# Inverse roots of the norms of x and y on ScalarE instead of GpSimd, with all orders and banks rewritten

**Profile.** The page is one execution under the profiler, slowest core; times in us unless marked ns, Lnnn a source line. Parts: engine busy times, 40 slices in busy tenths (PEclk is TensorE's granted clock), DMA queues, the critical chain, the costliest instruction groups (busy, mean ns, idle before and its releaser), DMA issues.

```text
span 361.3 us, 9942 instructions; the slowest of 8 cores (359.2 to 361.3 us)
## 1 busy us (share of the span) xinstructions
PE 334.3 (93%) x3544; PEld 274.0 (76%) x3544; DVE 308.9 (86%) x1063; ACT 266.8 (74%) x563; POOL 259.0 (72%) x410
## 2 busy tenths in 40 slices
PE   0698999999999999999788889999999999999995
PEld 0467788898888888877566567788888888888874
DVE  3869998889897887798799999998969999986554
ACT  3548678888785979679779997888848997685551
POOL 5598898998778777565237877978868778994420
PEclk9969999999999999999999999999999999999999
DMA  6971200000202101000000301100101111200001
GB/s 158 308 203 31 63 17 17 0 2 9 55 2 61 30 11 38 17 2 1 2 15 15 93 2 29 34 15 18 31 3 31 29 31 33 45 17 5 2 0 58
DMA packets 8865, 13.84 MB, mean 38 GB/s; under 512 B 1264, under 2 KB 3952, under 8 KB 8816
## 3 DMA queue, kind: packets, MB, share of 16 engines
q1 hardware_dynamic: 8816, 13.21, 14.4%
HBM read 5.23 MB, written 0.52 MB: 16 GB/s over the span
## 4 chain that ended last, share of the span: by engine, by line
PE 76%; DVE 15%; ACT 3%; issue 3%; DMA 1%; POOL 1%; SPq 0%; DVEq 0%; ACTq 0%
PE banks L536 21%; PE banks L621 10%; PE banks L585 8%; PE banks L601 7%; PE banks L562 7%; PE banks L512 6%; PE banks L514 5%; PE banks L513 5%; PE banks L637 5%; DVE ss L1002 2%; DVE S L1013 2%; DVE rsin L995 2%; DVE rot L995 2%; DMA small<-in_small 1%; DVE yn L1167 1%
## 5 line engine op out<-in xcount | busy, mean ns | idle before, releaser
L900 POOL TENSOR_TENSOR rot<-rot,rsin 128x512 f32<-128x512 f32 x64 | 81.5, 1281 | 5.4 <-DVE rsin L995 5.2
L1013 DVE CUSTOM_DVE_ANT_0 S<-banks,cst,rn 128x128 f32<-128x128 f32 x256 | 72.8, 346 | 11.2 <-PE banks L563 9.2
L926 POOL TENSOR_TENSOR S<-S,mn 128x512 f32<-128x512 f32 x64 | 66.2, 1040 | 14.4 <-DVE mn L1013 14.1
L512 PE MATMUL banks<-wqkv_hi,hT 128*128 128x512 f32 x96 | 44.8, 467 | 6.6 <-POOL hT_lo L893 4.0
L753 ACT ACTIVATE PT<-banks 128x512 f32<-128x512 f32 x64 | 37.5, 599 | 15.1 <-PE banks L536 14.9
L995 DVE TENSOR_TENSOR rot<-banks,rope 128x512 f32<-128x512 f32 x64 | 43.6, 682 | 4.9 <-ACT sq L717 4.5
L717 ACT ACTIVATE sq<-banks 128x512 f32<-128x512 f32 x64 | 36.7, 598 | 13.8 <-PE banks L514 8.3
L621 PE MATMUL banks<-mT,w 128*128 128x256 f32 (+1 forms) x192 | 44.8, 383 | 0.5 <-ACT mT L696 0.5
L995 DVE TENSOR_TENSOR rsin<-banks,rope 128x512 f32<-128x512 f32 x64 | 43.5, 680 | 0.0
L702 ACT ACT_TABLE_LOAD x30 | 38.5, 1283 | 3.4 <-POOL Va L888 2.9
L513 PE MATMUL banks<-wqkv_hi,hT_lo 128*128 128x512 f32 x96 | 39.4, 410 | 0.0
(11 more groups left out here) (133 smaller groups left out, 798.0 us busy)
## 6 DMA issues: line engine op xcount, KB each, us to landing
Va<-Vb SPq DMA_DIRECT2D x56, 130.0 KB, 2.3
w_in<-in_wqkv SPq DMA_DIRECT2D x3, 256.0 KB, 6.0
w_in<-in_wqkv SPq DMA_DIRECT2D x1, 768.0 KB, 7.0
w<-in_w SPq DMA_DIRECT2D x2, 341.0 KB, 7.5
xs<-in_x SPq DMA_DIRECT2D x4, 128.0 KB, 7.4
wo<-in_wo SPq DMA_DIRECT2D x1, 512.0 KB, 6.6
rope<-in_consts SPq DMA_DIRECT2D x1, 512.0 KB, 10.4
out<-xs SPq DMA_DIRECT2D x4, 128.0 KB, 1.8
```

The source lines that it names most:

```text
L512: pe.matmul(o, hi, wqkv_hi[:, u.layer, cols], start=True, stop=False)
L900: pool.tensor_tensor(c4[:, heads], c4[:, heads], s4[:, heads, 1::-1, :], ALU.add).then_inc(po_add, 1)
L926: pool.tensor_tensor(s4, s4, least, ALU.subtract).then_inc(po_S, 1)
L1013: m = dve.tensor_tensor_reduce(S[:, u.par, half, h % 4, :], banks[bank_of("scores", u.n, e)][:, P * j:P * (j + 1)], mask, rn[:, u.n % 4, h ...
```

**Timings so far.**

| quantity | before |
|---|---|
| median of 3 runs | 362.75 us (361.88 to 363.16) |
| profiled execution, own time | 363.05 us |
| its span, slowest core (cores: 359.2 to 361.3) | 361.3 us |
| TensorE matmul busy | 334.3 us (93%) |
| VectorE busy | 308.9 us (86%) |
| ScalarE busy | 266.8 us (74%), 38.5 us of it in 30 table loads |
| GpSimd busy | 259.0 us (72%) |
| granted TensorE clock, mean of the cores | 0.989 to 0.999 |

**Computes.**

```python
# x: (16, 512, 128) float32
x = x + 0.5 * _L0_ffn_ref(_layernorm(x, axis=-1), ...)
x = x + _L0_attn_ref(_layernorm(x, axis=-1), ...)
x = x + 0.5 * _L0_ffn_ref(_layernorm(x, axis=-1), ...)

# inside _L0_ffn_ref, for each of 2 layers
q, k, v = split(shift_token(x) @ wqkv)
q, k = rotary_xpos(l2norm(q) * qs, l2norm(k) * ksc)
x = x + local_attention(q, k, v) @ wo
h = layer_norm(shift_token(x)) @ w1 + b1
a, g = jnp.split(h, 2, axis=-1)
x = x + (a * gelu(g)) @ w2 + b2

# inside _L0_attn_ref
a = jnp.exp(-8.0 * gate_a * softplus(a_param))
normed_x = x * gate_x * sqrt(clip(1.0 - exp(2.0 * log_a), 1e-07))
p_prefix = clip(shifted cumprod(a, axis=1), 1e-07)
h = p_prefix * cumsum(normed_x / p_prefix, axis=1)
```

**Patch.** The 12 steps `x_std` (4) and `y_std` (8), an addition and a power by -0.5 on GpSimd for each, go. The steps `x_root` and `y_root` on ScalarE take their place: a logarithm with the small constant as its bias, then an exponential with scale -0.5. The power on GpSimd for the norm in the middle of the block (`inverse_std`, 16 times) stays. VectorE waits for ScalarE's semaphore instead of GpSimd's. The number and the kind of all other instructions stay the same, but nearly every place in the lists of the engines and nearly every bank is new.

```diff
+        eps_col = sb("eps_col", [P, 1])
+        ylv = sb("ylv", [P, 2 * TPS, SEQS])
+        xlv = sb("xlv", [P, TPS, SEQS])
...
+            def inverse_root(k, logs, roots, mean_var, log_done, done):
+                tables(LOG_EXP)
+                act.activation(logs, mean_var[:, :, 1], ACT.Ln, bias=eps_col[:]).then_inc(log_done, 1)
+                act_once.wait_ge(log_done, k + 1)
+                act.activation(roots, logs, ACT.Exp, scale=-0.5).then_inc(done, 1)
+
+            def x_root(p):
+                act_once.wait_ge(dv_xag, p.ended + 1)
+                inverse_root(p.ended, xlv[:, p.ended], xrs[:, p.ended], xmv[:, p.ended], ac_xlv, ac_xrs)
+
+            def y_root(p):
+                act_once.wait_ge(dv_yag, p.begun + 1)
+                inverse_root(p.begun, ylv[:, p.begun], yrs[:, p.begun], ymv[:, p.begun], ac_ylv, ac_yrs)
...
+            pool.memset(eps_col[:], EPS)
...
-            def inverse_stds(k, mean_var, roots, ve, rs_done):
-                pool.tensor_scalar(mean_var[:, :, 1], mean_var[:, :, 1], EPS, None, ALU.add).then_inc(ve, 1)
-                pool_once.wait_ge(ve, k + 1)
-                pool.tensor_tensor(roots, mean_var[:, :, 1], half_neg[:], ALU.pow).then_inc(rs_done, 1)
-            def x_std(p):
-                pool_once.wait_ge(dv_xag, p.ended + 1)
-                inverse_stds(p.ended, xmv[:, p.ended], xrs[:, p.ended], po_xve, po_xrs)
-
-            def y_std(p):
-                pool_once.wait_ge(dv_yag, p.begun + 1)
-                inverse_stds(p.begun, ymv[:, p.begun], yrs[:, p.begun], po_yve, po_yrs)
...
             def x_norm(p):
-                dve_once.wait_ge(po_xrs, p.ended + 1)
+                dve_once.wait_ge(ac_xrs, p.ended + 1)
...
             def y_norm(p):
-                dve_once.wait_ge(po_yrs, p.begun + 1)
+                dve_once.wait_ge(ac_yrs, p.begun + 1)
```

Of the tables, the lines of the changed steps and of two steps around them:

```diff
-    BETWEEN: dict(x_std="125 134 138 150"),
-    NORMS: dict(y_std="0 6 7 13 137 141 161 171"),
...
+         x_root="153 171 188 210"),
+         y_root="0 9 15 24 181 197 222 242"),
...
-         gate_tanh="156 172 189 210",
+         gate_tanh="161 178 199 220",
...
-    NORMS: dict(copy_y0="2 10 16 30 177 194 223 235"),
+    NORMS: dict(copy_y0="3 13 18 29 185 202 233 249",
...
-    NORMS: dict(y_stats="0 7 10 13 179 203 232 254",
+    NORMS: dict(y_stats="0 9 13 19 180 202 230 254",
```

More of the change, by code:

```diff
@@ L35 @@
 PE_AT = {
[L36 to L61, removed]
+    UNIT: dict(qk="1 2 12 15 26 29 45 58 79 82 100 111 127 133 152 169 212 219 224 236 252 265 271 281 288 318 321 334 "
+            "340 347 360 372",
+         values="4 6 8 14 18 22 33 50 84 86 104 115 130 151 157 168 213 222 225 228 254 255 268 286 293 325 327 337 "
+                "356 365 376 387",
+         turn_q="3 11 21 27 41 53 63 68 88 90 118 128 136 160 170 187 223 226 243 250 259 282 287 300 307 324 338 "
+                "345 349 361 366 389",
+         turn_k="7 19 28 36 48 59 69 85 92 103 119 132 142 161 167 191 227 231 247 256 274 280 294 301 320 330 341 "
+                "354 362 375 383 388",
+         scores="10 23 31 38 56 65 74 95 96 108 126 134 147 164 174 194 230 234 249 261 277 291 296 305 323 333 346 "
+                "357 371 378 392 393",
+         probs_0="16 30 39 46 66 72 91 102 112 116 138 144 156 171 188 198 235 238 258 266 283 297 308 311 336 344 "
+                 "359 367 384 395 397 405",
+         probs_1="20 34 40 51 70 73 94 105 113 120 143 148 165 177 190 202 237 241 260 270 284 299 309 312 343 348 "
+                 "364 373 386 396 399 406",
+         times_v0="24 32 43 54 75 77 97 109 122 124 145 153 172 180 192 204 239 244 263 272 289 303 313 315 350 352 "
+                  "369 379 390 401 403 408",
+         times_v1="25 37 44 55 76 78 98 110 123 125 146 154 173 181 193 205 240 245 264 273 290 304 314 316 351 353 "
+                  "370 380 391 402 404 409",
+         turn_o="35 42 49 57 80 83 107 114 129 135 149 158 178 183 203 208 246 248 269 276 298 306 319 322 355 358 "
+                "382 385 400 407 413 414"),
@@ L62 @@
+    PAIR: dict(out_proj="47 61 87 117 139 162 185 209 253 278 310 328 363 394 410 417",
+         mid="52 64 93 121 141 166 189 211 257 285 317 331 368 398 415 420",
+         norm_T="60 71 99 131 150 176 195 216 267 292 326 335 374 411 418 424",
+         hidden="62 81 101 137 155 179 197 217 275 295 329 339 377 416 421 425",
+         down="67 89 106 140 159 184 201 218 279 302 332 342 381 419 423 427"),
+    BETWEEN: dict(x_T="175 196 210 229",
          gates="182 199 215 232",
-         back="200 214 235 252"),
@@ L64 @@
-    NORMS: dict(y0_T="0 4 11 19 207 220 247 261"),
+         back="200 214 233 251"),
+    NORMS: dict(y0_T="0 5 9 17 206 221 242 262"),
     ONCE: dict(bias_of_w1="13"),
-    LAST: dict(turn_x="169 190 206 222 421 424 426 428")}
+    LAST: dict(turn_x="163 186 207 220 412 422 426 428")}
 ACT_AT = {
[L68 to L88, removed]
-         gate_tanh="156 172 189 210",
[L90 to L94, removed]
@@ L95 @@
-    NORMS: dict(copy_y0="2 10 16 30 177 194 223 235"),
-    ONCE: dict(round_wq="0",
-         round_wk="4",
[L98 to L102, removed]
-POOL_AT = {
[L104 to L119, removed]
-    BETWEEN: dict(x_std="125 134 138 150"),
-    NORMS: dict(y_std="0 6 7 13 137 141 161 171"),
[L122 to L125, removed]
@@ L126 @@
-DVE_AT = {
[L127 to L140, removed]
-    PAIR: dict(residual="50 62 81 105 122 138 160 194 256 278 299 312 342 363 374 378",
-         mid_stats="52 67 85 106 124 141 161 196 259 281 300 316 344 367 375 379",
-         mid_aggr="54 68 86 109 125 142 162 197 260 282 304 317 345 369 376 380",
-         gated="63 79 94 120 135 153 176 207 273 290 314 324 354 377 381 386",
-         result="66 84 96 123 137 159 181 210 276 293 318 328 358 383 385 388"),
-    BETWEEN: dict(x_stats="147 165 187 215",
-         x_aggr="149 167 188 217",
-         x_norm="151 172 193 221",
-         one_less="163 186 218 238",
-         sums_of_gate="157 189 209 233",
-         floor="158 191 211 236",
-         gated_x="166 190 208 241",
-         weigh_2="171 195 222 246",
-         sums="175 198 224 248",
-         state="177 199 227 250",
-         x2="178 201 230 252",
-         weigh="169 192 220 243"),
-    NORMS: dict(y_stats="0 7 10 13 179 203 232 254",
-         y_aggr="1 9 12 16 180 204 234 255",
-         y_norm="2 14 20 24 182 206 240 258"),
@@ new lines @@
+    UNIT: dict(squares="7 11 20 27 37 42 53 63 79 81 97 106 118 122 140 151 193 201 208 223 240 252 259 265 274 293 297 "
+                 "309 315 322 331 341",
+         values="12 17 21 26 30 33 43 59 86 88 105 110 123 139 147 150 195 209 214 217 241 246 257 270 277 300 302 "
+                "312 328 337 345 352",
+         norms="8 23 32 40 52 55 65 69 84 93 101 114 125 134 144 163 204 211 226 236 254 260 264 276 290 301 306 "
+               "319 324 333 339 347",
+         copy_q="10 19 35 38 50 60 68 74 87 89 112 119 129 145 152 168 207 218 232 238 245 268 272 282 288 299 313 "
+                "321 325 334 338 354",
+         copy_k="16 31 39 45 56 64 72 85 90 99 115 120 130 146 149 170 213 219 234 243 261 269 278 284 295 305 316 "
+                "326 332 344 350 353",
+         exps_0="28 41 48 54 70 76 91 100 107 111 128 133 142 155 167 179 221 228 244 253 267 280 286 291 310 318 "
+                "330 336 349 356 358 361",
+         exps_1="34 44 49 58 75 77 92 103 108 113 131 136 148 158 169 180 225 229 247 258 271 283 287 292 317 323 "
+                "335 343 351 357 359 362",
+         copy_out="46 51 57 62 82 83 102 109 121 126 137 143 160 162 183 186 237 239 255 263 281 285 294 298 327 "
+                  "329 348 355 360 363 366 367"),
@@ new lines @@
+    PAIR: dict(hi="5 14 22 36 73 94 104 132 190 203 235 251 266 289 308 320",
+         mid_norm="61 71 95 117 135 154 172 194 250 273 296 307 340 364 369 372",
+         copy_norm="66 78 96 124 138 157 174 196 256 275 303 311 342 365 370 373",
+         gelu="67 80 98 127 141 159 176 198 262 279 304 314 346 368 371 374"),
+    BETWEEN: dict(copy_x="156 177 191 216",
+         gate_tanh="161 178 199 220",
+         decays="165 182 200 224",
+         multiplier="175 187 205 230",
+         prefixes="164 189 206 231",
+         keep_x="166 173 192 215",
+         keep_x2="184 212 227 248",
+         x_root="153 171 188 210"),
@@ new lines @@
+    NORMS: dict(copy_y0="3 13 18 29 185 202 233 249",
+         y_root="0 9 15 24 181 197 222 242"),
+    ONCE: dict(round_wq="1",
+         round_wk="4",
+         round_wv="6",
+         round_next="25",
+         half_bias="116",
+         exp_of_a="2",
+         gain_of_w1="47")}
+POOL_AT = {
+    UNIT: dict(rotate_q="3 10 18 22 33 41 47 54 64 68 80 89 95 108 114 121 133 140 144 154 160 171 175 181 193 202 205 "
+                  "214 219 227 235 243",
+         rotate_k="6 13 20 26 35 43 49 59 65 69 85 90 97 109 116 122 134 141 148 157 162 172 176 189 199 203 208 "
+                  "218 222 233 242 248",
```

(84 more changed lines are left out.)

**Predicted.** TensorE was taken to bound the kernel away from start, end and recurrence, and VectorE's list the recurrence. 362.75 - 0.8 (start) - 0.5 (recurrence's shorter roots) + 0.4 (ScalarE's new work) gave about 361.8 us, range 359.5 to 364.3 us.

**Outcome.** Run time stayed within half a per cent, down by 0.37%.

The changed kernel takes 361.63 us at the median of its runs, beside 362.97 us for the kernel before in the same runs. The ratio is 0.9963, with a 95% interval of 0.9952 to 0.9974: faster by 0.37%, some 1.3 us.

What follows compares the result with a forecast made beforehand.

Steps and rivals of the forecast that it cites:

- faster: Whole kernel: faster by over 0.3%, chance 0.45, against 0.30 for within 0.3% and 0.25 for slower.
- The shorter root takes some 0.8 us off the start: At the start, 0.53 us and a short handoff replace a pair in the chain for 1.51 us; some 0.8 us go.
- The new orders and banks are priced at nothing on the mean: New orders and banks: no gain or loss on the mean, with a spread of about 2 us.
- The recurrence gives little, as VectorE bounds it, and ScalarE's new work takes as much back: Recurrence, 160 to 220 us: shorter roots give 0 to 1 us; ScalarE's 4.2 us of new work takes back 0 to 1.
- The strongest way to the other side: Recurrence: roots wait behind evictions and a table load, VectorE stands still; 8 steps at 0.3 us more give 365 us.
- The durations: Root steps: 12 pairs add about 6.3 us to ScalarE; a norm comes about 0.9 us sooner where nothing else holds it.
- No new table load: ScalarE's lists: each new step stands where the logarithm and exponential table is already loaded, so 30 loads as before.

**Why the prediction was right, and where its reasons weren't.**

**Forecast and outcome.** 361.8 us was forecast, with "faster" as the likeliest case; 361.63 us was measured, a ratio of 0.9963 (0.9952 to 0.9974). The sum had three terms: 0.8 us gained at the start by a shorter root, 0.1 us in the recurrence, and nothing on the mean for the new orders and banks. The total was right; its first and last terms were not. That they made up for each other is luck: a gain counted for the shorter root, which it doesn't give by itself, stood where the gain of the new opening was counted at nothing.

**The main cause.** The gain is that of the newly ordered opening, and it holds only with the third root of y off GpSimd. With the changed kernel's first 50 us and all the rest as before, the kernel took 0.9951 of the time of before, the whole gain. With the four roots of that opening put back on GpSimd it took 1.0066. With the third root alone put back it took 1.01, and with the other three put back and the third on ScalarE 0.9954. The new order makes the third statistics 2.1 us later on VectorE (they end at 19.0 us instead of 16.9) and starts their normalisation 1.8 us sooner (at 21.2 instead of 23.0 us). Before, the power was done at 18.6 us and had 4.4 us to spare. In the new order, placed behind the second `hT_lo` (a GpSimd step for which TensorE's next matmuls wait), it ends at 22.6 us, VectorE stands for 1.35 us, and the normalisation behind the wait takes 1.61 instead of 0.67 us; placed ahead of that `hT_lo`, with the 11 other roots also on GpSimd, the fourth unit still ended 0.9 us later than before. Up to the end of the fourth unit VectorE's waits came to 3.2 us before, 1.4 us in the changed kernel, and 4.9 us in the new opening with power; its normalisations ran longer than their shortest time by 1.3, 0.1 and 1.1 us; and the fourth unit ended 1.9 us earlier and 2.0 us later than before in the last two. Which of the exchanged places in the opening make this loss smaller was not taken apart.

**"The shorter root takes some 0.8 us off the start" (the step that failed).** The prediction read from the chain of waits that an addition and a power held the end for 1.51 us there, and put 0.53 us in their place. In the lists of before, with the first four roots on ScalarE alone, the kernel took 363.31 us, a ratio of 1.0018 (1.0009 to 1.0028): slower, if anything. The two pieces stood in the chain one after another, but with nearly no wait behind them: VectorE stood for that root for only 0.4 us. With these roots on ScalarE VectorE's waits up to the fourth unit did fall, from 3.2 to 1.2 us, but its normalisations took 2.4 us more. Most of that is the pair that reads the third root. It took 1.70 and 1.31 us instead of 0.34 us each, beside two GpSimd operations on two inputs of 768 and 512 elements per partition that begin 0.7 us sooner once GpSimd has no roots to make. Here a piece of the chain was no measure of what its removal gives.

**"The new orders and banks are priced at nothing on the mean" (failed too).** The new opening, with its roots on ScalarE, was the gain: the fourth unit ends 1.4 us earlier with the lists of before behind it, and 1.9 us in the changed kernel. It can't be priced apart from the root. With GpSimd's power in all 12 places the new lists took 370.96 us, a ratio of 1.021.

**"The recurrence gives little, as VectorE bounds it, and ScalarE's new work takes as much back" (held).** From the fourth unit at 60 us to the last at 338 us the lead went from 1.9 to 1.8 us. In between single units swing by more than 1 us. The new lists and the 8 roots there gained, together, nothing that can be measured: behind the opening of before they took 364.30 us, a ratio of 1.0031, with 0.7 us of it lost where the two halves of the lists meet. How much the shorter roots gave there and how much ScalarE took back was not measured apart.

**"The strongest way to the other side is roots that wait in ScalarE's crowded list" (near to what other lists show).** With all 12 roots on ScalarE in the lists of before the kernel took 369.57 us, a ratio of 1.0169, and 5.7 us of the loss arose in the recurrence, where VectorE waited 3.2 us for ScalarE's gelu, up to 1.9 us at once, and only 1.0 us for a root: the roots themselves were less late than what stood behind them in ScalarE's list. The 365 us that the prediction gave was too low a price for these lists. The new lists of the changed kernel keep clear of it: the longest wait of VectorE for ScalarE from 160 to 215 us is 0.9 us, for a root.

**The durations.** 12 pairs on ScalarE were put at 6.3 us and took 5.9 us (2.3 + 1.6 + 1.2 + 0.8); GpSimd's busy time fell by 11.6 us. The 0.78 us that the prediction read for the addition was the longest one; the 8 additions of y took 0.29 us on the mean and those of x 0.22 us. So a root came about 0.5 us sooner, not 0.9 us, where nothing else held it. The logarithm took 289 ns, more than the 217 ns of the one without a bias column, and the exponential 204 ns, less than the 308 ns of the one with such a column. The Trainium skill, "ScalarE: Activation LUTs", section "What ACT_TABLE_LOAD costs", says that each pointer operand of one column adds about 93 ns. The traces are near it: 72 ns and 104 ns lie between these neighbours, whose tiles differ too (128x2 and 128x16).

**"No new table load" (held).** There are 30 loads before and after, 1283 ns each, because every new step runs while the set with logarithm and exponential is loaded. The Trainium skill, "ScalarE activation tables: per-element evaluation and per-set limits", section "What a function is on this engine", puts two functions of different sets one load of 1283 ns apart and asks for none inside a set; the 30 loads here, and the 1283 ns of each, agree.

**The clock.** From 10 to 35 us the granted clock is 0.86 to 1.00 on the cores of the kernel before, 0.93 to 1.00 with the new opening, and 0.82 to 0.88 where the third root is back on GpSimd. On one core of the last it is at the lower level, 0.50 (1.2 GHz), from 24 to 30 us, behind 4 us in which TensorE was busy for 1.6 us; with that opening's roots all on ScalarE TensorE was busy for 2.8 us of them and the clock stayed at 1.00. What the lower clock adds to that loss was not measured apart. In the lists of before with the first four roots on ScalarE it is at 0.50 from 18 to 24 us, but VectorE had no idle time in these 6 us. The clock isn't the cause of the gain: on the two cores that ran at 0.999 and above both in the kernel before and in the one with the new opening and the rest of before, the span fell from 359.2 and 359.9 us to 357.8 and 358.6 us.

**What to carry to other kernels.**

In a kernel whose engines work down fixed lists, a cheaper operation and a new order can be one change, of which neither half has a price of its own. Here each alone cost 0.2 to 2.1%, and together they gained 0.4%. Look in the trace for the slack between a result and its reader, not for the operation's duration: the third root had 4.4 us to spare on GpSimd, and making it and three others shorter gained nothing; in the new order it had none on GpSimd, and cost 1.5%. Then look at what the relieved engine does sooner, and at instructions that run longer than their shortest time: a sum of waits doesn't show them.

To find where such a change gains, compare the end of the same instruction, unit by unit, in both traces, and then exchange the halves of the lists at the place where the lead appears.

**What was unexpected.**

One instruction pair of 0.94 us (0.22 + 0.72) on an engine that was far from full over the whole kernel (GpSimd is busy for 247.4 of 359.9 us in the changed one) moved the time by 1.5%: with the new opening and the rest of before, from 0.9951 of the time of before with the first four roots on ScalarE to 1.01 with the third of them on GpSimd. The wait in front of VectorE was only 1.35 us. Behind it the normalisation took 0.94 us longer, VectorE waited 1.3 us for the scores instead of 0.4 and 1.2 us for the squares instead of 0.5, and the granted clock was 0.73 instead of 1.00 from 20 to 35 us on the same core. At the fourth unit all this had come to 3.6 us, about 1%; the traces don't place the rest of the 1.5%.

A normalisation on VectorE of 0.34 us took up to 1.7 us, and each long one ended just behind a GpSimd operation on two inputs, of 256 to 768 elements per partition, that ran beside it. A profile counts this as busy time, so VectorE looks fuller (40.8 against 39.1 us between 10 and 52 us on one core, in the lists of before with the first four roots on ScalarE) and no work is done sooner.

A lead or a lag of the opening is carried through the remaining 280 us and grows or shrinks by less than 0.2 us, as long as the lists behind it are the same: all five kernels that altered only the opening show it, with leads of 1.2 and 1.4 us and lags of 0.3, 2.1 and 2.2 us.
